# Two of the 25 picks on TensorE instead of one in the first graph of a two-layer graph kernel

### What does this kernel compute?

```python
h = relu(layernorm(x))
idx   = first 25 columns with adj != 0, in rising order   # top_k of -arange
agg   = max over the 25 rows h[idx]                       # against 0 where the degree is <= 25
x     = x + relu(concat(h, agg) @ W0 + b0)
h = relu(layernorm(x)); wh = h @ W1
s     = leaky_relu(wh @ a1 + (wh @ a2)^T)
x     = x + softmax(where(adj > 0, s, -9e15)) @ wh
```

### Which lines change?

In the first graph POOL gathers 23 rows, and picks 24 and 25 come from TensorE. The stage "d" makes the other product: its pick is transposed into the bank of z_ps, its one-hot matrix stands in a half of e (both unused so early), its 16 products with the table run behind the second layer's products at the end of the step, and ACT copies the row at the end of its own step.

```diff
--- before.py
+++ after.py
@@ -36,7 +36,7 @@
 P = 128
 GRAPHS, NODES, CH = 8, 2048, 256
 PICKS = 25
-GATHERED = PICKS - 1
+GATHERED, FIRST_GATHERED = PICKS - 1, PICKS - 2
 TILES_PER_GRAPH = NODES // P
 TILES = GRAPHS * TILES_PER_GRAPH
 LAST_GRAPH = TILES - TILES_PER_GRAPH
@@ -65,10 +65,10 @@
 
 
 PHASES = [
-    (0, 2, "nbpf", "nbpfgl"),
-    (2, 4, "nbpfguh", "nbpfguhs"),
-    (4, 16, "nbpfguhs", "nbpfguhs"),
-    (16, 18, "nbpguhs", "nbpguhsol"),
+    (0, 2, "nbpf", "nbpfgdl"),
+    (2, 4, "nbpfgduh", "nbpfgduhs"),
+    (4, 16, "nbpfgduhs", "nbpfgduhs"),
+    (16, 18, "nbpgduhs", "nbpguhsol"),
     (18, 20, "nbpgusoca", "nbpgusoam"),
     (20, 32, "nbpgusoamr", "nbpgusoamr"),
     (32, 34, "nbpgusoamr", "nbpgusoamrl"),
@@ -138,6 +138,14 @@
 def in_slot(tile, slot):
 
     return (tile - slot) // 2 + 1
+
+
+def gathers(tile, slot, stages):
+
+    first = TILES_PER_GRAPH // 2
+    if "h" in stages:
+        return in_slot(tile, slot) * FIRST_GATHERED
+    return in_slot(tile, slot) * GATHERED - first * (GATHERED - FIRST_GATHERED)
 
 
 def graph_layers(nc, x, adj, w0, b0, w1, a1, out):
@@ -266,6 +274,8 @@
         z_ps = ps("z_ps", [P, NODES])
         pt_other = byte_ps.rearrange("p (a b) -> p a b", b=P)
         pt_flat = pt_ps[:].rearrange("p a b -> p (a b)")
+        pick2_ps, row2_ps = z_ps[:, 0:P], z_ps[:, 1024:1024 + CH]
+        one_hot2 = e[:, 1, :].rearrange("p (t n) -> p t n", n=P)
         row_ps, pick_ps = pt_flat[:, 0:CH], pt_flat[:, CH:CH + P]
 
         weights_loaded, x_first_loaded = sem("weights_loaded"), [sem(f"x_first_loaded{i}") for i in range(3)]
@@ -282,6 +292,7 @@
         nbr_made, nbr_ps_made, nbr_t_made, byte_made = sem("nbr_made"), sem("nbr_ps_made"), sem("nbr_t_made"), sem("byte_made")
         vals_made, picks_made = sem("vals_made"), sem("picks_made")
         gather_h_loaded, pick_ps_made = sem("gather_h_loaded"), sem("pick_ps_made")
+        second_hot_made, row2_ps_made, row2_copied = sem("second_hot_made"), sem("row2_ps_made"), sem("row2_copied")
         one_hot_made, row_ps_made, row_copied = sem("one_hot_made"), sem("row_ps_made"), sem("row_copied")
 
         agg_made, ha_ps_made, ha_t_made, y_made = sem("agg_made"), sem("ha_ps_made"), sem("ha_t_made"), sem("y_made")
@@ -373,6 +384,7 @@
                     table_rows = first_table[0:NODES, :]
                 else:
                     hold(sp, row_ps_made, k - 1)
+                    sp.wait_ge(row2_ps_made, TILES_PER_GRAPH)
                     table_rows = table[bass.ds(graph % TABLE_GRAPHS * TABLE_ROWS, NODES), :]
                 sp.dma_start(gather_h[:], table_rows.rearrange("(t p) c -> p t c", p=P)).then_inc(gather_h_loaded, 16)
 
@@ -426,7 +438,7 @@
                             pool.wait_ge(stored, NORM_LEAD // 2 * 16)
                     wait(pool, agg_made, k - 1)
                     hold(pool, picks_made, k + 1)
-                    for i in range(GATHERED):
+                    for i in range(FIRST_GATHERED if "f" in stages else GATHERED):
                         pool.indirect_dma_start(
                             out=rows[:, slot, i * CH:(i + 1) * CH], out_offset=None,
                             in_=first_table if "f" in stages else table,
@@ -546,6 +558,10 @@
                     dve.tensor_tensor(one_hot[:], pick_ps.unsqueeze(1).broadcast_to(wide),
                                       source_key[:].unsqueeze(2).broadcast_to(wide),
                                       ALU.is_equal).then_inc(one_hot_made, 1)
+                    if "d" in stages:
+                        dve.tensor_tensor(one_hot2, pick2_ps.unsqueeze(1).broadcast_to(wide),
+                                          source_key[:].unsqueeze(2).broadcast_to(wide),
+                                          ALU.is_equal).then_inc(second_hot_made, 1)
 
                 def group_round(part):
 
@@ -609,7 +625,7 @@
                     hold(dve, s2_made, split + 1)
                     dve.tensor_tensor(s2_rest[:], s2_ps, s2_parts[:, split_cols], ALU.subtract).then_inc(rest_made, 1)
                 if "u" in stages:
-                    dve.wait_ge(rows_loaded[slot], in_slot(upd, slot) * (GATHERED * 16))
+                    dve.wait_ge(rows_loaded[slot], gathers(upd, slot, stages) * 16)
                     wait(dve, ha_ps_made, upd)
                     wait(dve, rest_made, upd)
                     if at(k, UPDATE_LAG):
@@ -624,7 +640,10 @@
                     after(grouped)
                     grouped = group_round(2)
                 if "u" in stages:
-                    maximum(range(16, PICKS - 1))
+                    maximum(range(16, FIRST_GATHERED))
+                    if "h" in stages:
+                        dve.wait_ge(row2_copied, upd + 1)
+                    maximum(range(FIRST_GATHERED, GATHERED))
                     last_maximum()
                 if "s" in stages:
                     hold(dve, middle_made, split + 1)
@@ -864,6 +883,9 @@
                     act.activation(wh[:, bass.ds(place, 1), 0:CH], wh_ps[:, 0:CH], ACT.Copy)
                     act.activation(s1[:, bass.ds(place, 1)], wh_ps[:, CH:CH + 1], ACT.Copy, scale=1 - LEAKY_SLOPE)
                     act.activation(s2_parts[:, bass.ds(place * P, P)], s2_ps, ACT.Copy).then_inc(s2_made, 1)
+                if "d" in stages:
+                    hold(act, row2_ps_made, k)
+                    act.activation(rows[:, 1 - slot, FIRST_GATHERED * CH:GATHERED * CH], row2_ps, ACT.Copy).then_inc(row2_copied, 1)
 
             run_steps(act, step)
 
@@ -967,6 +989,8 @@
                         pe.wait_ge(pt_made, (mul + 1) * CHUNKS)
                     else:
                         wait(pe, row_copied, k - 1)
+                    if "d" in stages:
+                        pe.transpose(pick2_ps, top_keys[:, FIRST_GATHERED:GATHERED].broadcast_to([P, P]), ident[:])
                     pe.transpose(pick_ps, top_keys[:, GATHERED:PICKS].broadcast_to([P, P]), ident[:]).then_inc(pick_ps_made, 1)
                 if "c" in stages and "t" not in stages:
                     score()
@@ -1003,6 +1027,13 @@
                     for j in range(2):
                         last = pe.matmul(s2_ps, w2_bc[:, j, :], h2_t[:, j, :], start=j == 0, stop=j == 1)
                     last.then_inc(wh_ps_made, 1)
+                if "d" in stages:
+                    pe.wait_ge(second_hot_made, k)
+                    pe.wait_ge(gather_h_loaded, 16)
+                    for node_tile in range(TILES_PER_GRAPH):
+                        last = pe.matmul(row2_ps, one_hot2[:, node_tile, :], gather_h[:, node_tile, :],
+                                         start=node_tile == 0, stop=node_tile == TILES_PER_GRAPH - 1)
+                    last.then_inc(row2_ps_made, 1)
 
             run_steps(pe, step)
 
```

### What did one profiled run look like?

How to read it: one execution, slowest core, us unless ns; L and a number is a source line. 1 busy time by engine, 2 the same in 40 slices (tenths; PEclk the granted TensorE clock), 3 DMA queues, 4 the chain that set the end, 5 groups by cost and what they waited for, 6 DMA issues and landing times. The chain is left out here.

```text
span 4127.0 us, 66939 instructions
## 1 busy us (share of the span) xinstructions
PE 3324.9 (81%) x18436; PEld 2609.3 (63%) x18436; DVE 3295.8 (80%) x10072; ACT 1914.6 (46%) x2544; POOL 2924.8 (71%) x3105
## 2 busy tenths in 40 slices
PE   3565678888888888888888888888888888888889
PEld 2453456666666666666666666666666666666667
DVE  6777778888888878887888878888788888887855
ACT  3222245454545445544545454454454554545356
POOL 5777777777777777777777777777777777777700
PEclk9677679999999999999999999999999999999989
DMA  7555566668666776667666676666766666666533
GB/s 250 167 155 170 163 209 204 208 205 217 214 195 208 205 207 215 198 208 204 211 211 203 208 191 220 209 205 198 218 203 208 204 191 217 198 199 195 156 117 109
DMA packets 330988, 812.47 MB, mean 197 GB/s; under 512 B 67555, under 2 KB 199398, under 8 KB 297830
## 3 DMA queue, kind: packets, MB, share of 16 engines
q0 software_dynamic: 147456, 402.85, 35.3%
q1 hardware_dynamic: 130694, 359.98, 24.7%
q10 hardware_dynamic: 52704, 48.00, 3.5%
HBM read 756.02 MB, written 54.53 MB: 196 GB/s over the span
## 5 line engine op out<-in xcount | busy, mean ns | idle before, releaser
L430 POOL DMA_INDIRECT rows<-table,picks x2688 | 2552.2, 949 | 857.7 <-issue 803.6
L992 PE MATMUL pt_ps<-gather_h,one_hot 128*128 128x256 f32 x4096 | 961.9, 395 | 46.1 <-DVE one_hot L546 46.0
L918 PE MATMUL att_ps<-wh,prob_t 128*128 128x257 f32 (+1 forms) x4096 | 982.1, 383 | 4.5 <-ACT prob_t L806 3.7
L532 DVE TENSOR_TENSOR update_ps<-update_ps,rows 128x256 f32<-128x256 f32 x2816 | 968.3, 429 | 0.0
L992 PEld LDWEIGHTS pt_ps<-gather_h,one_hot 128*128 128x128 f32 x4096 | 799.1, 198 | 207.5 <-issue 62.2
L918 PEld LDWEIGHTS att_ps<-wh,prob_t 128*128 128x128 f32 x4096 | 750.0, 193 | 99.2 <-ACT prob_t L806 7.9
L430 POOL DMA_INDIRECT rows<-first_table,picks x384 | 364.5, 949 | 145.7 <-issue 135.6
L883 PE MATMUL nbr_ps<-ident_b,nbr_sign 128*128 128x128 bf16 x2048 | 177.0, 236 | 355.6 <-ACT nbr_sign L757 330.7
L529 DVE SCALAR_TENSOR_TENSOR update_ps<-update_ps,rows 128x256 f32<-128x256 f32 x256 | 97.8, 428 | 390.0 <-DMA rows<-table,picks 349.0
L843 ACT ACTIVATE h<-x,ln_shift,ln_scale 128x256 f32<-128x256 f32 x128 | 76.8, 600 | 695.0 <-DVE ln_shift L691 695.0
L883 PEld LDWEIGHTS nbr_ps<-ident_b,nbr_sign 128*128 128x128 bf16 x2048 | 138.4, 105 | 404.5 <-issue 221.8
(11 more groups left out here) (105 smaller groups left out, 4299.5 us busy)
## 6 DMA issues: line engine op xcount, KB each, us to landing
adj_pick<-adj SPq DMA_DIRECT2D x128, 1024.0 KB
adj_att<-adj SPq DMA_DIRECT2D x128, 1024.0 KB, 5.3
rows<-table,picks POOLq DMA_INDIRECT x2688
x_upd<-x SPq DMA_DIRECT2D x128, 128.0 KB
x_rows<-x ACTq DMA_DIRECT2D x128, 128.0 KB
x_att<-x_rows SPq DMA_DIRECT2D x128, 128.0 KB
out<-result ACTq DMA_DIRECT2D x128, 128.0 KB
gather_h<-table SPq DMA_DIRECT2D x7, 2048.0 KB
```

What stands on the lines that cost most here:

```text
L430: pool.indirect_dma_start(out=rows[:, slot, i * CH:(i + 1) * CH], out_offset=None, in_=first_table if "f" in stages else table, in_offset= ...
L532: written[i % 2] = done(dve.tensor_tensor(half, half, place, ALU.max))
L918: last = pe.matmul(att_ps[:, 0:CH + 1], prob_t[:, q, j, :], wh[:, bass.ds(place, 1), :], start=node_tile == 0, stop=node_tile == TILES_PER ...
L992: last = pe.matmul(row_ps, one_hot[:, node_tile, :], gather_h[:, node_tile, :], start=node_tile == 0, stop=node_tile == TILES_PER_GRAPH - 1)
```

### What were the times without the change?

| | |
|---|---|
| median of three runs | 4125.5 us (4120.91 to 4126.01) |
| profiled execution | 4128.77 us, span 4127.0 us |
| busy share of the span | PE 81%, DVE 80%, POOL 71%, ACT 46% |
| POOL, gathers: count, mean of one | 2688 and 384 (first graph), 949 ns |
| POOL, last gathers | 24 between 3900 and 3950 us, none after |
| gathers by stretch of the first graph | 25 in each 30 us from 90 to 150 and from 530 to 560 |
| gathers by stretch later | 79 to 80 in each 100 us from 600 to 900 |
| granted clock, 50 us stretches, 100 to 600 us | 0.61 to 0.76 |
| granted clock, 600 to 900 us | 0.98, 0.95, 0.95 |
| PE product with w0 (L986), mean of one | 636 ns from 120 to 440 us, 457 ns over the span |
| DVE one_hot (L546), mean of one | 2282 ns |
| DVE waits for the first layer's product (L668), 120 to 440 us | 17.8 us in 10 waits |
| SP issues in one step | adj_pick 312.48 us, x_upd 313.02 us, h_upd 313.52 us |

### Faster or slower?

Change in run time: +0.3%.

| | before | after |
|---|---|---|
| median of 13 runs | 4120.91 us (4116.31 to 4129.32) | 4133.65 us (4126.92 to 4145.02) |
| ratio to before | | 1.003, 95% interval 1.0021 to 1.0039 |
| span of the profiled execution | 4127.0 us | 4133.1 us |
| mean step in the first graph, from the picks of tile 3 to those of tile 13 (tiles counted from 0) | 30.14 us | 30.69 us |
| last gather of the first graph starts | 519.5 us | 525.3 us |

The account below looks back on a forecast made before the run. A first-graph loop through PE and ACT was taken as the bound: its terms sum to 30.9 us a step against POOL's 30.0 before, so 14 full steps lose some 13 us. Forecast 4140 us, range 4108 to 4170 us.

Parts of the forecast that it names:

- POOL set the pace in the first graph: First graph: 24 gathers of 1.25 us make a 30.0 us step; one fewer in 16 steps could gain 20 us.
- The reading that POOL waited for nothing but its own issue: First graph, kernel before: POOL never waits for other engines; a gather costs 0.95 us plus 0.30 us.
- a loop through PE and ACT: First graph: second row's product, copy, sign, transposes and first row's product in series, 30.9 us a step against 30.0.
- The loop was summed to 30.9 us: First-graph step: 7.3 product, 0.5 copy, 6.8 sign to transposes, 0.9 transposes, 5.8, 7.2 and 2.4 us.
- two transposes: The picks' transposes on PE, after the sign in each first-graph step, put at 0.9 us.
- the first row's product: PE's product for the first TensorE-made row, after the first layer in each first-graph step, put at 7.2 us.
- 14 full steps: First-graph steps at 30.9 us against 30.0, forecast to lose some 13 us together.
- The load of h_upd: Issued behind the sign and a 1 MB load; slack falls from 7.7 to about 4.6 us, perhaps adding a microsecond to some steps.
- DVE's second compare: DVE's second one-hot in each first-graph step, 2.28 us, partly fills its 1.8 us wait for the first layer.
- The rival: First graph: fuller PE holds high clock, loop falls under 28.8 us, POOL gains 20 us, about 4107 us; chance of faster 0.25.

### Why was the prediction right?

Forecast were 4140 us, slower, with a range of 4108 to 4170 us; measured were 4133.65 us, 12.7 us above the 4120.91 us of the kernel before. The forecast was 14.5 us above the 4125.5 us known then. The main cause of the slowdown: in the first graph ACT copied the second row at the end of its step, ahead of the sign of the next adjacency tile, and stood there 6.3 us a step until PE had made the row. So the 7.1 us product lay in series with the sign and the transposes behind it, in a loop of PE and ACT of 30.7 us a step, above the 30.1 us at which POOL had set the pace. With the copy alone moved behind the sign, and all the work kept, the kernel took 4112.72 us beside 4129.46 us for the kernel before, 0.36% less by the ratio of the runs (0.22% to 0.51%), at 28.8 us a step. The direction and the mechanism were forecast; that the size fits so well is in part luck, as the points on the loop show.

- **POOL set the pace in the first graph, and a gather less in 16 steps is worth 20 us.** Right. The kernel before with 23 gathers and nothing in place of the 24th took 0.50% less (0.36% to 0.63%, 14.9 to 26.0 us; the medians are 15.2 us apart), its step fell from 30.1 to 28.95 us, and the last gather of the first graph started 19.9 us earlier. The reading that POOL waited for nothing but its own issue was nearly so: it also waited 1.5 us for picks in 320 us. In that stretch of before (120 to 440 us) POOL was busy 242.3 us, DVE 236.5 us and PE 188.1 us. The Trainium skill, Perfetto Trace Analysis, section Identifying the Most-Contended Engine, names the engine with the highest occupancy as the one to work on first, and section Optimization Strategy says that this engine can change over time. The trace agrees: over the whole span PE leads (81%, POOL 71%), in this stretch POOL does. For TensorE the same section calls the busy share of its matmuls no good measure of how close it is to its peak, so the 81% say who is busiest and not how near a limit PE is.
- **The gain would be lost to a loop through PE and ACT.** Right, and shown from both sides. With 15 of the 16 products of the second row left out the kernel took 0.35% less than before; with the copy moved, 0.36% less. With POOL gathering 24 rows again beside the extra product, the step was 30.81 us against 30.69: the saved gather no longer mattered.
- **The loop was summed to 30.9 us.** Near the mean, but not by its terms. Ten steps of the changed kernel took 30.69 us on average, and eleven turns of the loop 30.8 us: seven of about 30.0 us and four of about 32.0 us. The short turn from 284.48 to 314.50 us is 0.9 us below the sum. From the product's start to the picks' transposes it took 13.7 us where the sum had 14.6, two transposes counted as 0.9 us came to 0.46 us, and from there to the first row's product it took 6.4 us in place of 5.8. The long turns come from a term that was set too low: the first row's product was put at 7.2 us and took 8.9 us in them. The kernel before has this too (from 267.75 to 276.69 us its product took 8.9 us), but there it was hidden behind POOL. So in the steady steps a loop of 30.0 us ate up POOL's gain, and the four long turns made the loss.
- **14 full steps would lose 0.9 us each, 13 us in all.** The total came out close by errors against each other. The step lost 0.55 us, not 0.9 (30.14 to 30.69). But the first steps, which the sum left out, were already 3.5 us behind at the picks of tile 3 (counted from 0), and at tile 13 it was 9.0 us. Part of that is there at the start: at tile 1 all four kernels that make a second row were 1.6 to 2.7 us behind the kernel before, the one with 23 gathers and no second row was 0.6 us ahead. No run says why.
- **The load of h_upd, issued behind the sign, might come late.** It didn't. In the step read it was issued at 325.23 us and the transpose that reads it ran at 328.95 us without a wait on it; 3.7 us were enough, and no wait for this load shows between 120 and 440 us.
- **DVE's second compare would partly fill its wait for the first layer.** Right: between 120 and 440 us that wait fell from 17.8 us to 1.8 us. In the kernel with the copy moved, DVE makes the compare too and POOL still isn't held up.
- **The rival: a fuller PE holds its high clock and shortens the loop.** The granted clock did rise, from 0.71 to 0.82 between 120 and 440 us, but not where the loop needed it. Granted clock by stretch of a step, before and then after (window, length, busy us of PE, PEld, DVE, ACT and POOL, clock, DMA share, GB/s):

```profile
309.60:317.20 7.60, 2.56 (x34) 2.01 (x33) 6.17 (x20) 4.88 (x7) 5.77 (x7) 0.68 0.69 234
317.20:321.20 4.00, 0.44 (x6) 0.15 (x4) 3.83 (x12) 0.00 (x0) 3.09 (x4) 0.50 0.75 255
321.20:327.00 5.80, 5.09 (x15) 3.51 (x15) 4.48 (x9) 0.60 (x1) 4.28 (x6) 0.59 0.36 106
327.00:334.20 7.20, 7.20 (x35) 6.28 (x34) 6.54 (x31) 0.60 (x1) 5.53 (x6) 1.00 0.43 125
```

```profile
314.40:321.60 7.20, 7.18 (x35) 6.00 (x33) 5.85 (x19) 0.61 (x3) 5.59 (x6) 1.00 0.43 126
321.60:328.70 7.10, 2.31 (x33) 1.89 (x34) 4.85 (x15) 4.64 (x5) 5.27 (x7) 0.76 0.67 220
328.70:335.50 6.80, 6.11 (x16) 3.93 (x15) 6.06 (x7) 0.60 (x1) 5.21 (x6) 0.50 0.59 196
335.50:344.40 8.90, 8.90 (x35) 7.52 (x34) 8.00 (x35) 0.60 (x1) 5.31 (x6) 0.80 0.35 103
```

The added product itself ran at full clock (1.00, that is 2.4 GHz). Then PE was busy for 2.3 of 7.1 us while ACT and PE took turns, the clock fell, and the first layer's products ran at 0.50, 1.2 GHz. Between 120 and 440 us one of them took 647 ns on average, and 636 ns in the kernel before. In this step the clock came back only during the next row's product, which so took 8.9 us; that is the long step. The Trainium skill, TensorE: Matmul & The Clock Gate, section What's actually happening, says that the clock is gated to half unless recent activity releases it. The trace agrees: 0.50 behind the stretch with little work, 1.00 in the dense one. The mean clock went up because a dense stretch was added, not because the half-speed stretch went away. In the kernel with the copy moved, the stretch between the two was shorter, 3.9 us with PE busy for 1.7 us (309.1 to 313.0 us). There the clock was still 1.00 in the step read, and 0.70 from 313.4 to 319.0 us, in the first layer's products. So a small part of what this rival hoped for came, 0.6 us in that step, but only once the copy was out of the way.

What stays open: the timed difference is 12.7 us and that of the spans of the profiled pair 6.1 us. The profiled execution of the kernel before was 7.9 us above its median, and no run says in which steps those lie. Nor does one say what makes the first row's product slow in some turns beyond the late return of the clock that the step read shows. Whether the kernel with the copy moved (0.36%) is really short of the full 0.50% can't be said; the intervals overlap, and its median (4112.72 us) is even below that of the kernel with 23 gathers and no second row (4114.27 us).

### What carries over to other kernels?

When work moves to an idle engine, look at who copies its result out: an engine that runs its list in order and waits there holds up all that stands behind it, and the list's place of the copy can decide between 0.3% slower and 0.36% faster. Put such a copy behind work that the same engine can do meanwhile, here the 1.9 us sign that PE needs next. And price a gain by leaving the step out with nothing in its place; waits read while another engine set the pace are not a floor. A limit of 30.2 us a step, added up from such waits, was no limit here: steps took 28.8 us once POOL had a gather less and the copy stood behind the sign.

### What did the runs show of the hardware?

- In the step read the clock fell from 1.00 to 0.50 within a stretch of 7.1 us in which PE was busy for 2.3 us, right after 7 us at full clock. The first layer's products behind it took 647 ns each on average in the kernel with a mean clock of 0.82, and 636 ns in the kernel with 0.71. A mean clock over a stretch says little about the products that follow a pause.
- The same 16 one-hot products took 7.17 us where the clock stood at 1.00 from their start (305.1 to 312.3 us) and 8.9 us where it came back only while they ran (0.80 from 335.5 to 344.4 us).
- Indirect gathers of 128 rows of 1 KB each ran back to back at 1.25 us (0.95 us busy and 0.30 us between them), 24 a step before and 23 a step in the three kernels of the experiments in which POOL set the pace, whatever DVE, PE and ACT did beside it.
